# Six buffers for the expert weights, and the projection's bias by a matmul of 128 rows

**Trace summary.** One profiled execution on the slowest core, in us unless ns is written; L12 is line 12 of the kernel. 1 busy time (PEld: TensorE's weight loads), 2 busy tenths in 40 slices (PEclk: granted clock), 3 DMA queues, 4 the chain that ended last, 5 costly groups with the idle time before them and its releaser, 6 DMA issues.

```text
span 1079.9 us, 12237 instructions
## 1 busy us (share of the span) xinstructions
PE 922.7 (85%) x4665; PEld 647.2 (60%) x4665; DVE 718.9 (67%) x860; ACT 266.3 (25%) x629; POOL 344.7 (32%) x213
## 2 busy tenths in 40 slices
PE   2997899999999882766679855998999999999798
PEld 1476678677778872666578543334455555557365
DVE  7269899999999971950054576127688787877443
ACT  2332111122122211434301226122121112112431
POOL 2245586676777780200078000007000000002400
PEclk9998899999998886999955568999999999999899
DMA  6000111300011139556621000000000000000001
GB/s 251 1 1 1 56 51 44 91 1 1 1 39 46 54 107 170 162 185 188 178 98 42 5 1 1 0 0 1 0 1 1 1 0 1 1 1 1 6 33 39
DMA packets 30805, 50.16 MB, mean 46 GB/s; under 512 B 14880, under 2 KB 20896, under 8 KB 30240
## 3 DMA queue, kind: packets, MB, share of 16 engines
q1 hardware_dynamic: 28704, 45.24, 15.2%
q0 software_dynamic: 2048, 4.20, 1.3%
HBM read 38.55 MB, written 10.88 MB: 46 GB/s over the span
## 4 chain that ended last, share of the span: by engine, by line
PE 62%; DVE 22%; DMA 7%; issue 5%; SPq 3%; ACT 1%; POOL 1%; DVEq 0%; ACTq 0%; POOLq 0%
PE ps L1427 10%; PE ps L1124 6%; DMA tH<-experts 6%; PE ps L1242 5%; PE ps L1113 5%; PE ps L1319 4%; DVE tJ L484 4%; PE ps L1388 3%; DVE tK L470 3%; PE ps L1415 3%; PE ps L1395 3%; DVE ps L477 2%; PE ps L1403 2%; PE ps L1158 2%; PE ps L1357 2%
## 5 line engine op out<-in xcount | busy, mean ns | idle before, releaser
L1124 PE MATMUL ps<-tK,fx 128*128 128x128 f32 x1024 | 137.8, 291 | 25.1 <-DVE tK L470 25.1
L1554 POOL TENSOR_TENSOR tK<-tJ,tDE 128x1024 f32<-128x1024 f32 x56 | 122.2, 2182 | 99.5 <-PE ps L1138 54.6
L739 DVE TENSOR_TENSOR_SCAN tDE<-wt,tF 128x1024 f32<-128x1024 f32 x64 | 151.2, 2407 | 1.9 <-PE ps L1427 1.9
L1124 PEld LDWEIGHTS ps<-tK,fx 128*128 128x128 f32 x1024 | 128.1, 203 | 40.6 <-DVE tK L470 27.0
L1113 PE MATMUL ps<-wt,tC 128*128 128x384 f32 x256 | 93.7, 511 | 0.0
L477 DVE TENSOR_TENSOR ps<-tG,ps 128x1024 f32<-128x1024 f32 x64 | 78.2, 1221 | 23.1 <-PE ps L1127 18.1
L1158 PE MATMUL ps<-tI,tH 128*128 128x128 f32 x312 | 47.9, 301 | 53.1 <-DMA tH<-experts 52.0
L1427 PE MATMUL ps<-tDE,tK 128*128 128x512 f32 x192 | 88.5, 593 | 0.2 <-DVE tDE L739 0.2
L1590 POOL TENSOR_TENSOR tA<-tA,tI 128x4096 f32<-128x4096 f32 x1 | 8.9, 8904 | 237.3 <-ACT tI L1035 237.3
L484 DVE TENSOR_TENSOR tJ<-tJ,ps 128x1024 f32<-128x1024 f32 x64 | 79.8, 1246 | 2.2
L470 DVE TENSOR_TENSOR tK<-tJ,ps 128x1024 f32<-128x1024 f32 x64 | 78.0, 1220 | 2.2
(11 more groups left out here) (227 smaller groups left out, 1465.2 us busy)
## 6 DMA issues: line engine op xcount, KB each, us to landing
tH<-experts SPq DMA_DIRECT2D x39, 578.0 KB, 3.8
slots_y<-tI SPq DMA_DIRECT2D x9, 256.0 KB, 4.6
tA<-x SPq DMA_DIRECT2D x4, 512.0 KB, 5.4
slots_x<-tG SPq DMA_DIRECT2D x1, 2048.0 KB, 14.3
tDE<-x SPq DMA_DIRECT2D x1, 2048.0 KB, 10.9
out<-tA SPq DMA_DIRECT2D x8, 256.0 KB, 2.1
tH<-last SPq DMA_DIRECT2D x1, 1344.0 KB, 8.0
maps<-tJ SPq DMA_DIRECT2D x1, 1024.0 KB, 3.9
```

What stands on the lines that cost most here:

```text
L739: v.tensor_tensor_scan(ring[k % RING], pole, xb, 0.0, ALU.mult, ALU.add).then_inc(s("pole_scanned"), 1)
L1124: last = t_.matmul(guess[a], lhsT=ident, rhs=prodk[a][:, k * P:(k + 1) * P], start=k == 0, stop=a == 0 and k == HD - 1)
L1554: link(g.tensor_tensor(prodq[a].rearrange("p (k h j) -> p k h j", k=HD, h=H), state(t + 1, a), q, ALU.mult))
```

**Starting point.**

| what | value |
|---|---|
| median of 3 runs | 1075.77 us (1072.98 to 1076.73) |
| the profiled execution, time / span | 1081.74 us / 1079.9 us |
| TensorE (PE) busy | 922.7 us, 85% |
| VectorE (DVE) busy | 718.9 us, 67% |
| GpSimd (POOL) busy | 344.7 us, 32% |
| ScalarE (ACT) busy | 266.3 us, 25% |
| chain that ended last, "DMA tH<-experts" | 6% of the span |
| loads of expert weights | 39 of 578.0 KB (KB of 1024 bytes), median 3.8 us to landing |

**Reference program.**

```python
q = _short_conv(xn @ Wq.T + bq, wq_conv, bq_conv)      # k and v alike; taps over 4 tokens
o = _delta_rule(q, k, v, beta)                         # a scan over the tokens, 16 heads of 8
x = x + _rmsnorm(o, norm_w) @ Wo.T + bo + _L0_ffn_ref(xn, ...)

# _L0_ffn_ref: the best one of 8 experts for each token
idx = argmax(softmax(xt @ Wr + br))
h = relu(einsum('te,td,edf->tf', onehot, xn, W1) + b1[idx])       # 128 -> 512
y = (einsum('te,tf,efd->td', onehot, h, W2) + b2[idx]) * gates    # 512 -> 128
```

**Modification.** There are six buffers in place of three: the first three stay in `tH`, the new three lie in `tC`, which holds the transposed input of the projection until its last step. So loads 0 to 2 are issued as before, loads 3 to 5 once the last projection is done, and each later load waits for the block six before it. The stores of the sorted results move back in the order by four loads. The matmul that adds the biases takes all 128 rows of its two operands, of which rows 5 to 127 are zero in the bias table, in place of the first 5. The scaling of q and the norms' constant stay on VectorE, as they were.

```diff
-WB = 3
+WB = 6
-        bias_rows = W["wqkvT"][0:K0 + 1, :]
+        bias_rows = W["wqkvT"]
-        WX = [tH[:, n * WE:(n + 1) * WE] for n in range(WB)]
+        WX = [(tH, tC)[n // 3][:, n % 3 * WE:(n % 3 + 1) * WE] for n in range(WB)]
             sp.wait_ge(s("expert_ready"), 1)
-            for i in range(WB):
+            for i in range(3):
                 load_expert(i)
...
             sp.wait_ge(s("qkv_done"), T)
             sp.dma_start(wt[:, 0:width(LATE)], late_d).then_inc(late_in, 16)
+            for i in range(3, WB):
+                load_expert(i)
...
                 for i in range(first, last):
                     load_expert(i)
-                    if i % 4 == 2 and i >= 6:
-                        store_sorted((i - 6) // 4)
+                    if i % 4 == WB % 4 and i >= WB + 4:
+                        store_sorted((i - WB - 4) // 4)
...
-            for g in range((NT - 1 - 6) // 4 + 1, NG):
+            for g in range((NT - 1 - WB - 4) // 4 + 1, NG):
                 store_sorted(g)
...
-            v.tensor_tensor(bias_rows, Z["taps"][0:K0 + 1, :], Z["bqkv"][0:K0 + 1, :],
+            v.tensor_tensor(bias_rows, Z["taps"], Z["bqkv"],
                             ALU.mult).then_inc(s("bias_rows_ready"), 1)
...
-                there = (Z["present"][:, t * P:(t + 1) * P] if t < K0 - 1 else F["ones"])[0:K0 + 1, :]
+                there = (Z["present"][:, t * P:(t + 1) * P] if t < K0 - 1 else F["ones"])
                 t_.matmul(z, lhsT=there, rhs=bias_rows, start=False, stop=True).then_inc(s("qkv_done"), 1)
```

**Effect.** Change in run time: -5.2%.

The kernel after takes 1019.19 us (median of 4 runs, 1015.03 to 1024.59), the kernel before 1075.65 us in the same runs: ratio 0.9481, 95% interval 0.9433 to 0.9530. That is 56.5 us less. The profiled execution took 1015.03 us, with a span of 1013.2 us.

What follows compares the result with a forecast made beforehand. The prediction took weight-load latency to bound the mixture: 26 blocks at 2.45 us plus some 4 us from 432.2 end near 500, moving what follows forward some 40 us, plus 1 us for a shorter gap: 1034 us, range 1022 to 1050.

Steps and rivals of the forecast that it cites:

- The mixture is bound by the latency of its loads, not by TensorE or by bandwidth: Mixture behind the scan: a load follows a load every 6.5 to 7 us, so a block takes about 3.5 us.
- The pace becomes TensorE's, 2.45 us a block, and 4 us go at a low clock: Mixture behind the stall: six buffers keep up to five loads in flight; 26 blocks from 432.2 end near 500.
- The way to slower: Mixture and bias matmuls: shared bandwidth saves only three blocks (10 us), 128 rows cost 32 matmuls half a microsecond each: 1081 us; slower 0.03.
- The stall behind the scan stays, and three more blocks run inside it: Before the mixture's pace: the load issued at 421.85 still lands at 432.2, but is now block 13's, not block 10's.
- The states land at the same time as the mixture's end: End of the mixture: last load issued six blocks earlier, states land near 500 instead of 541.3, moving what follows some 40 us.
- The wider bias matmul streams the same columns and adds nothing: Bias matmuls on 128 rows: same columns streamed, so no time added or gained.

**Why the prediction was right in direction and 15 us short.**

The main cause of the measured outcome is the depth of the queue of weight loads, as forecast: with six buffers and the bias left on 5 rows the kernel takes 1030.73 us, against 1077.82 for the kernel before in the same runs. That is 47 us of 56.5 (1075.65 less 1019.19) or 58.6 (1077.82 less 1019.19). The rest is the wider bias matmul: with three buffers and 128 rows the kernel takes 1069.22 us, 8.6 us less than before, and putting 5 rows back into the changed kernel costs 11.5 us. The forecast was 1034 us, 1022 to 1050, and 1019.19 was measured. Two steps failed, in the same direction: the wider bias matmul was put at nothing and gave 8.6 to 11.5 us, and the pace of a block was put at 2.45 us and was 2.27. With the first alone put right the forecast would have been 1022.5 to 1025.4 us, just inside its range. Against the buffers alone (1030.73) it was 3 us off.

Of the 48 us that the mixture gave in the traces, an estimate from their block times: three blocks fewer behind the stall, at 3.6 us each, make 11 us, the quicker pace of the other 26 makes 35, and the shorter wait behind the mixture (2.7 us instead of 5.0) 2.

*The mixture is bound by the latency of its loads, not by TensorE or by bandwidth.* Right. With three buffers a load followed a load in the chain every 7.1 us in the mean (6.5 to 8.1; the forecast read 6.5 to 7), TensorE was busy 62.8 of 92 us and the DMA moved 185 GB/s. With six buffers TensorE is busy 58.85 of 59.70 us, the DMA moves 287 GB/s, and of 26 waits for weights one is left. From the end of the stall to the end of the mixture a block takes 3.6 us with three buffers (105 us for 29 blocks), 2.7 with four (74.9 us for 28) and 2.3 with six (59.0 us for 26).

The Trainium skill, "DMA: Bandwidth & Descriptors", section "Anatomy of one DMA — SWDGE (gpsimd) path", gives a transfer a constant part of about 2.0 us beside its bytes over 436 GB/s. By it, an estimate, 592 KB would take 3.4 us; it is stated for another path of issue, transfers by GpSimd, and the loads here are issued by SyncE. The quickest landing in the traces is near it at 3.3 us; the median is 3.8 with three buffers and 5.1 with six.

*The pace becomes TensorE's, 2.45 us a block, and 4 us go at a low clock.* The mechanism was right, the term too large: that is 68 us for the 26 blocks behind the stall, and they took 59.0 us (417.27 to 476.3), or 2.27 a block with the start at low clock in it. That start cost about 2.2 us: the first block took 4.20 us, the later ones 2.0. The busy time of matmuls had been read as the work of a block, 2.3 us. By the records it was 2.4, as one record in 19 is of a transposition, which makes 26 blocks of the 493 records and not 27. But the busy time of blocks that stand between waits is more than blocks in a row need, as there the records overlap: in the trace after, an up projection lasts 1.06 us and the next group of instructions starts 0.89 us after its start, so a block is 2.0 us and a transposition of 0.44 us for every four. The clock did not differ (0.96 before and after, from the end of the stall to the end of the mixture).

*The way to slower: overlapping loads share the bandwidth and keep 3.5 us a block, and 128 rows cost each bias matmul half a microsecond.* Neither came. The landing did grow, from 3.8 to 5.1 us, but with up to five loads in flight the blocks did not wait for it, and a bias matmul of 128 rows made the projection 0.39 us shorter.

*The stall behind the scan stays, and three more blocks run inside it.* Right: the load that ends it was issued at 421.85 and landed 10.36 us later, and now at 406.84 and 10.38 us; TensorE waits 13.8 us for it where it waited 20.6.

*The states land at the same time as the mixture's end.* Nearly right: 478.2 against 476.3 us, and TensorE loses 2.7 us there. The mixture with what follows up to the transposes takes 61.7 us from the end of the stall instead of 109.9, a gain of 48 us where some 40 were forecast.

*The wider bias matmul streams the same columns and adds nothing.* This is the step that failed outright: a term put at nothing without a look at the weight loads. It does stream the same columns, and adds nothing itself, but the narrow one cost its neighbours something: the weight loads into and out of a 5-row matmul were not hidden behind the matmuls around them. The pitch from projection to projection fell from 3.62 to 3.23 us, and 32 x 0.39 = 12.5 us left TensorE's work. About 10 us of them reached the end of the scan: with six buffers and the same granted clock of 0.96 up to there, it ended at 399.4 us with 5 rows and at 389.4 with 128; TensorE waited 5.3 us longer for VectorE instead. There was a sign beforehand: the loads at the bias matmuls began only with their own matmul, after 17.4 us of idle time of the loader in 32 projections. The share of busy time hid it, as TensorE was 93% busy in the scan (241.8 of 260 us between 60 and 320 us).

The clock is not the main cause, though it seems to have a part in the traces: between 60 and 320 us the granted clock was 0.95 before, 0.95 with 128 rows and three buffers, 0.96 with six buffers and 5 rows, and 0.97 with both. At the same 0.95 the scan ended 12 us earlier with 128 rows and three buffers. The profiled execution of before (1081.74 us) lies above its median and that of after (1015.03 us) below; their spans are 66.7 us apart where the medians are 56.5 apart, so times of the trace date the gain, and medians size it.

The Trainium skill, "TensorEngine Tiling (Array Packing)", section "Key Properties", says that a change of the tiling mode drains TensorE, and its section "Available Configurations" lists modes of 128, 64 and 32 rows. The measurements fit that rule: 5 and 64 rows between matmuls of 128 pay 0.39 us, 96 and 100 do not. That the array changes its mode is not itself seen in a trace here; why the loads are not hidden stays open.

**What to carry to other kernels.**

Count the loads in flight, not the buffers: a buffer that is released late makes the pace the landing time plus the hand-overs divided by the loads in flight, and the landing time grows with them (3.8, 4.7 and 5.1 us here with three, four and six buffers, as medians of a run's 39 loads). Deepen the queue until the engine that consumes is always busy, and see that what stands behind the last load in the same queue gets issued earlier too. Between full matmuls, pad a short contraction with zero rows if zeros are to be had: here, by the pitch, 96 rows were as good as 128 and 64 as bad as 5. The sign in the trace is a weight load that begins only with its own matmul. Idle time of the loader ended by "issue" is not enough of a sign: the 128-row matmuls of 512 columns in a later stage have 39.7 us of it, though their loads begin under the matmul ahead.

**What the runs showed of the hardware that was not expected.**

- A bias matmul (two records) of 5 or 64 rows among matmuls of 128 rows costs 0.39 us more than one of 96, 100 or 128 rows (3.62 against 3.23 us a projection), though its own load takes 0.18 us against 0.19 and its columns stream in the same 0.48 us at least.
- With one queue of SyncE and six buffers the weights and the stores of results together reached 287 GB/s over 60 us, 1.6 times the rate of three buffers, for a median landing of 5.1 us instead of 3.8.
- The eight records of transposes behind the mixture took 1.09 us at a granted clock of 1.00 (100 rows, after a wait of TensorE of 2.2 us), 1.30 us in the kernel after, where the clock fell from 1.00 to 0.50 while they ran (2.7 us), and 1.96 to 1.97 us at 0.50 in the other six traces, after waits of 2.7 to 5.0 us. A wait of 2.7 us came out both ways, so the wait ahead alone does not tell at which clock they run.
